# One gathered tile of 96 fetched row by row by ScalarE in the first of three graph convolutions

**Profile.** How to read it: one execution, slowest core, us unless ns; L and a number is a source line. 1 busy time by engine, 2 the same in 40 slices (tenths; PEclk the granted TensorE clock), 3 DMA queues, 4 the chain that set the end, 5 groups by cost and what they waited for, 6 DMA issues and landing times. The chain is left out here.

```text
span 4344.3 us, 105650 instructions
## 1 busy us (share of the span) xinstructions
PE 3204.5 (74%) x18082; PEld 2634.9 (61%) x18082; DVE 2644.6 (61%) x10662; ACT 1467.3 (34%) x4120; POOL 3178.6 (73%) x3366
## 2 busy tenths in 40 slices
PE   5888888888667777777766776767676676767776
PEld 4665566665456666666655666666565565656665
DVE  5888778888766666666654444444443555555555
ACT  4776667666522222222221121111111111111111
POOL 5777777777377777777767777777776777777776
PEclk7878888888778888888877777777777767777777
DMA  6333333333222222222222222222221222222222
GB/s 171 99 98 97 95 98 99 98 95 98 57 71 69 69 69 70 69 69 70 68 56 60 61 60 60 61 60 60 60 61 53 67 67 67 67 67 67 67 67 60
DMA packets 345612, 323.36 MB, mean 74 GB/s; under 512 B 167017, under 2 KB 278581, under 8 KB 345526
## 3 DMA queue, kind: packets, MB, share of 16 engines
q0 software_dynamic: 105344, 215.71, 17.7%
q1 hardware_dynamic: 235220, 105.12, 9.2%
q10 hardware_dynamic: 4962, 1.61, 0.2%
HBM read 289.59 MB, written 32.45 MB: 74 GB/s over the span
## 5 line engine op out<-in xcount | busy, mean ns | idle before, releaser
L783 POOL DMA_INDIRECT rows<-h_tab,idx_stage x2461 | 2334.1, 948 | 800.5 <-issue 676.5
L1356 PE MATMUL bank<-arena,rows 128*128 128x128 f32 x4992 | 1122.7, 340 | 866.3 <-DMA rows<-h_tab,idx_stage 809.4
L1356 PEld LDWEIGHTS bank<-arena,rows 128*128 128x128 f32 x4992 | 811.9, 221 | 1130.6 <-DMA rows<-h_tab,idx_stage 978.0
L1378 PE MATMUL bank<-arena,w_all 128*128 128x128 f32 x4992 | 1002.2, 385 | 2.5 <-ACT arena L1425 2.5
L783 POOL DMA_INDIRECT rows<-q_tab,idx_stage x831 | 798.4, 961 | 259.3 <-issue 230.1
L1378 PEld LDWEIGHTS bank<-arena,w_all 128*128 128x128 f32 x4992 | 963.2, 296 | 6.1 <-ACT arena L1425 3.1
L814 ACT CAST idx_stage<-src_c 128x4 int32 (+1 forms) x832 | 158.9, 191 | 2363.5 <-PE bank L1356 2171.6
L1536 DVE TENSOR_TENSOR acc<-acc,bank 128x16 f32 x2496 | 431.2, 173 | 705.3 <-PE bank L1378 438.5
L1515 DVE TENSOR_SCALAR arena<-iota_row,arena 128x128 f32<-128x128 f32 x1664 | 490.3, 367 | 15.4
L1425 ACT COPY arena<-bank 128x512 f32<-128x512 f32 x624 | 361.4, 579 | 0.0
L916 PE MATMUL bank<-ident,rows 128*128 128x128 f32 x832 | 204.5, 322 | 154.0 <-DMA rows<-q_tab,idx_stage 134.8
(11 more groups left out here) (206 smaller groups left out, 3584.9 us busy)
## 6 DMA issues: line engine op xcount, KB each, us to landing
rows<-h_tab,idx_stage POOLq DMA_INDIRECT x2461
arena<-h_tab SPq DMA_DIRECT2D x2304, 0.5 KB
arena<-h_tab ACTq DMA_DIRECT2D x1792, 0.5 KB
arena<-reset_tab SPq DMA_DIRECT2D x104, 256.0 KB
h_tab<-arena SPq DMA_DIRECT2D x209, 64.0 KB, 2.1
p_ring<-p_tab SPq DMA_DIRECT2D x832, 12.0 KB
arena<-fac_tab SPq DMA_DIRECT2D x832, 0.8 KB
arena<-h_tab SPq DMA_DIRECT2D x208, 64.0 KB
```

The source lines that it names most:

```text
L783: pool.indirect_dma_start(rows[0:n, t, :], None, table, bass.IndirectOffsetOnAxis(ap=idx_stage[0:n, t:t + 1], axis=0)).then_inc(row_landed ...
L1356: last = nc.tensor.matmul(banks[c][:, t * P:(t + 1) * P], rows[:, slot * GROUP + t, :], onehot[:, c, t, :], start=(t == 0), stop=True, ski ...
L1378: last = nc.tensor.matmul(banks[4 + q][:, 0:2 * GROUP * WINDOW].rearrange("p (t n) -> p t n", n=WINDOW), w_here[:, r * P:(r + 1) * P], z_s ...
```

**Old kernel.**

- time, median of 3 runs: 4346.96 us (4345.37 to 4354.27)
- profiled execution: 4345.97 us, span 4344.3 us
- TensorE busy: 3204.5 us, 74%
- GpSimd busy: 3178.6 us, 73%
- VectorE busy: 2644.6 us, 61%
- ScalarE busy: 1467.3 us, 34%
- granted TensorE clock, mean: 0.782
- gathers from the convolutions' tables (line 783): 2461, mean 948 ns

**Reference program.**

```python
def rgcn_conv(x, src, dst, etype, W, root, bias):
    xw = jnp.einsum('nd,rdo->rno', x, W)               # W: [8, 128, 128]
    seg = etype * n + dst
    counts = jax.ops.segment_sum(jnp.ones(src.shape), seg, num_segments=r * n)
    norm = 1.0 / jnp.maximum(counts[seg], 1.0)
    msg = xw[etype, src] * norm[:, None]
    agg = jax.ops.segment_sum(msg, dst, num_segments=n)
    return agg + x @ root + bias
...
res = x @ res_w + res_b
h = jax.nn.relu(rgcn_conv(x, src, dst, edge_type, W1, root1, b1))
h = res + jax.nn.relu(h)
h = jax.nn.relu(rgcn_conv(h, src, dst, edge_type, W2, root2, b2))
h = res + jax.nn.relu(h)
h = jax.nn.relu(rgcn_conv(h, src, dst, edge_type, W3, root3, b3))
h = res + jax.nn.relu(h)
```

**Modification.** The first convolution gets a plan of its own: spells of 24 groups, no rows for SyncE, six a step for ScalarE (22 steps bring 128 rows), seven such tiles in all. TensorE's and ScalarE's loops there turn every 24 groups, the start of the loop comes after 24 steps (16 before), and GpSimd's loop holds 24 groups (four before). SyncE's loop stays at four; it loads the row indices at step 0. The other two convolutions keep their plan.

```diff
-    SPELL = 12
-    FAR_GROUP = SPELL - SLOTS
-    FAR_START = FAR_GROUP + 1
-    FAR_TILES = GROUPS // SPELL - 1
-    FAR_SP, FAR_ACT = 6, 5
+    PLANS = (by_rows(24, 0, 6, GROUPS), by_rows(12, 6, 5, GROUPS), by_rows(12, 6, 5, GROUPS))
...
+def by_rows(spell, sp, act, groups):
+    group = spell - SLOTS
+    assert spell % SLOTS == 0 and spell * (sp + act) >= P and max(sp, act) <= FAR_CELLS // 2
+    return ByRows(spell, sp, act, group, group + 1, groups // spell - 1)
...
+            with pool.Fori(1, plan.tiles) as m:
+                for b in range(turns):
+                    body(m * turns + b, FAR_SLOTS if b == turns - 1 else ())
...
+            pace_sp = (plan.spell, -(-16 // plan.spell), 1) if plan and plan.sp else (SLOTS, LEAD)
+            pace_pe = (plan.spell, -(-16 // plan.spell), 1) if plan else (SLOTS, LEAD)
...
-                    gather_rows(pool, table, z_done, not first)
+                    gather_rows(pool, table, z_done, plan)
...
-                        if not first and active(s, 0, GROUPS):
+                        if plan and active(s, 0, GROUPS):
                             if isinstance(s, int) and s == 0:
                                 load_far_indices(sp)
-                            far_rows(sp, SP, s, k)
+                            if plan.sp:
+                                far_rows(sp, SP, s, k)
...
-                    run_steps(pe, step, GROUPS, 9, *((SLOTS, LEAD) if first else (SPELL, 2, 1)))
+                    run_steps(pe, step, GROUPS, 9, *pace_pe)
...
-                        if not first and k == FAR_START and active(s, 0, GROUPS) and later(s, SPELL):
+                        if plan and k == plan.start and active(s, 0, GROUPS) and later(s, plan.spell):
...
                             act.wait_ge(far_landed, m * (P * 16))
                             nc.scalar.copy(rows[:, 0, :], far).then_inc(far_copied, 1)
-                        if not first and active(s, 0, GROUPS):
+                        if plan and active(s, 0, GROUPS):
                             far_rows(act, ACTE, s, k)
...
                             act.wait_ge(cluster_done, s - 2 - FEWER)
+                            if first and plan:
+                                stand(act)
...
-                    run_steps(act, step, GROUPS, 10, *((SLOTS, LEAD) if first else (SPELL, 2, 1)))
+                    run_steps(act, step, GROUPS, 10, *pace_pe)
```

More of the change, by code:

```diff
@@ L24 @@
+from collections import namedtuple
 from contextlib import ExitStack
@@ L38 @@
 WINDOW = 16
+FAR_CELLS = 16
 GROUP = 4
@@ L46 @@
 EXP_LIMIT = 30.0
+ByRows = namedtuple("ByRows", "spell sp act group start tiles")
+def by_rows(spell, sp, act, groups):
+    group = spell - SLOTS
+    assert spell % SLOTS == 0 and spell * (sp + act) >= P and max(sp, act) <= FAR_CELLS // 2
+    return ByRows(spell, sp, act, group, group + 1, groups // spell - 1)
 def run_steps(engine, step, count, lag, unroll, rounds=2, peeled=0):
@@ L82, in build_gnn @@
     TILES = GROUPS * GROUP
-    SPELL = 12
-    FAR_GROUP = SPELL - SLOTS
-    FAR_START = FAR_GROUP + 1
-    FAR_TILES = GROUPS // SPELL - 1
     FAR_SLOTS = (0,)
-    FAR_SP, FAR_ACT = 6, 5
-    FAR_CELLS = 16
-    assert FAR_GROUP % SLOTS == 0 and (FAR_TILES * SPELL + FAR_GROUP + 1) * GROUP * P <= E
-    assert max(FAR_SP, FAR_ACT) <= FAR_CELLS // 2 and SPELL * FAR_SP + SPELL * FAR_ACT >= P
+    PLANS = (by_rows(24, 0, 6, GROUPS), by_rows(12, 6, 5, GROUPS), by_rows(12, 6, 5, GROUPS))
+    assert len(PLANS) == LAYERS
+    assert all((f.tiles * f.spell + f.group + 1) * GROUP * P <= E for f in PLANS if f)
     BLOCKS = -(-(TILES + GROUP * SLOTS) // P)
@@ L770, in build_gnn, with gather_rows @@
         reset_flat = reset_tab.rearrange("t e -> (t e)")
-        def gather_rows(pool, table, reader_done, by_row=False):
+        def gather_rows(pool, table, reader_done, plan=None):
             def body(i, left_out=()):
@@ L785, in body @@
                                                     ).then_inc(row_landed[t], 16)
-            if not by_row:
+            if plan is None:
                 body(0)
@@ L791, in gather_rows @@
                 return
-            far_body = FAR_GROUP // SLOTS
-            for i in range(SPELL // SLOTS):
+            turns = plan.spell // SLOTS
+            for i in range(turns):
                 body(i)
[L795 to L800, removed]
+            with pool.Fori(1, plan.tiles) as m:
+                for b in range(turns):
+                    body(m * turns + b, FAR_SLOTS if b == turns - 1 else ())
+            for b in range(turns):
+                body(plan.tiles * turns + b, FAR_SLOTS if b == turns - 1 else ())
+            for i in range((plan.tiles + 1) * turns, GROUPS // SLOTS):
                 body(i)
@@ L1212, in build_gnn, with far_tile @@
         far = take([P])
-        far_idx = take([FAR_TILES + 1, SPELL, FAR_CELLS], I32, 1, 16)
+        far_cells = take([max((f.tiles + 1) * f.spell for f in PLANS if f) * FAR_CELLS], I32, 1, 16)
         LEAD = 4
-        def far_tile(s, k):
-            at = (k + SPELL - FAR_START) % SPELL
+        def far_tile(far_plan, s, k):
+            at = (k + far_plan.spell - far_plan.start) % far_plan.spell
             if isinstance(s, int):
-                m = (s + SPELL - FAR_START) // SPELL
-                return at, m if 1 <= m <= FAR_TILES else None
-            return at, (s - k) // SPELL + (1 if k >= FAR_START else 0)
+                m = (s + far_plan.spell - far_plan.start) // far_plan.spell
+                return at, m if 1 <= m <= far_plan.tiles else None
+            return at, (s - k) // far_plan.spell + (1 if k >= far_plan.start else 0)
         def conv_sweep(layer, windows):
@@ L1233, in conv_sweep @@
             END = 13 if final else 12
+            plan = PLANS[layer]
+            far_idx = None if plan is None else far_cells[:, 0:(plan.tiles + 1) * plan.spell * FAR_CELLS].rearrange(
+                "p (m q r) -> p m q r", q=plan.spell, r=FAR_CELLS)
+            pace_sp = (plan.spell, -(-16 // plan.spell), 1) if plan and plan.sp else (SLOTS, LEAD)
+            pace_pe = (plan.spell, -(-16 // plan.spell), 1) if plan else (SLOTS, LEAD)
             def pair_base(engine, g):
@@ L1252, in far_rows @@
             def far_rows(issuer, engine, s, k):
-                at, m = far_tile(s, k)
+                at, m = far_tile(plan, s, k)
                 if m is None:
                     return
-                cell, first_row, n = (0, at * FAR_SP, FAR_SP) if engine == SP else (
-                    FAR_CELLS // 2, SPELL * FAR_SP + at * FAR_ACT, FAR_ACT)
+                cell, first_row, n = (0, at * plan.sp, plan.sp) if engine == SP else (
+                    FAR_CELLS // 2, plan.spell * plan.sp + at * plan.act, plan.act)
                 n = min(n, P - first_row)
@@ L1261, in far_rows @@
                     if isinstance(s, int) and at == 0 and m == 1:
-                        issuer.wait_ge(far_known, 64)
+                        issuer.wait_ge(far_known, 32 * sum(1 for share in (plan.sp, plan.act) if share))
                     _, nodes = nc.values_load_multi_w_load_instructions(
@@ L1271, in load_far_indices @@
             def load_far_indices(sp):
[L1273 to L1280, removed]
+                spell, tiles = plan.spell, plan.tiles
+                whole, here = tiles * spell * GROUP * P, plan.group * GROUP * P
+                for cell, at, n in ((0, here, plan.sp), (FAR_CELLS // 2, here + spell * plan.sp, plan.act)):
+                    if n:
+                        sp.dma_start(far_idx[:, 0:tiles, :, cell:cell + n],
+                                     src[0:whole].rearrange("(a m e) -> a m e", a=1, m=tiles)[:, :, at:at + spell * n]
+                                     .rearrange("a m (q r) -> a m q r", r=n)).then_inc(far_known, 16)
+                        sp.dma_start(far_idx[:, tiles, :, cell:cell + n],
+                                     src[whole + at:whole + at + spell * n].rearrange("(a q r) -> a q r", a=1, r=n)
+                                     ).then_inc(far_known, 16)
             with nc.Block() as block:
@@ L1324, in step @@
                                          h_rows[:, q, :]).then_inc(rows_stored[q], 16)
-                    run_steps(sp, step, GROUPS, END, *((SLOTS, LEAD) if first else (SPELL, 2, 1)))
+                    run_steps(sp, step, GROUPS, END, *pace_sp)
                     for q in range(2):
@@ L1344, in step @@
                             for t in range(GROUP):
-                                if first or slot or t not in FAR_SLOTS:
+                                if plan is None or slot or t not in FAR_SLOTS:
                                     rows_here(pe, j, slot, t)
                                 else:
-                                    u = (k - 3) % SPELL // SLOTS
-                                    m = j // SPELL if isinstance(j, int) else (s - k) // SPELL
-                                    if u == FAR_GROUP // SLOTS and later(m, 1):
```

(11 more changed lines are left out.)

**Outcome.** Change in run time: -0.17%.

| | before | after |
|---|---|---|
| median of 20 runs | 4346.49 us (4342.74 to 4354.27) | 4338.77 us (4334.8 to 4344.53) |
| ratio, 95% interval | | 0.9983 (0.9977 to 0.9989) |
| span of the profiled execution | 4344.3 us | 4336.1 us |
| gathers from the convolutions' tables | 2461 | 2454 |

The kernel became 7.7 us faster by the medians; the ratio says 0.17%, 4.8 to 10 us by its interval. Single runs of either kernel spread over some 10 us, more than the whole effect, so the stage in the trace is the sharper gauge.

What follows compares the result with a forecast made beforehand. The prediction took GpSimd's gathers to bound the first convolution, one every 1.25 us; seven fewer save 8.7 us, so 4347 - 8.7 = 4338.3 us. It forecast 4338.5 us, range 4334 to 4347 us.

Steps and rivals of the forecast that it cites:

- GpSimd's chain of gathers: First convolution: one gather starts every 1.25 us and sets the bound; seven fewer end GpSimd 8.7 us sooner.
- the sum: Whole kernel: 4347 us less 8.7 us for seven gathers in the first convolution, 4338.3 us.
- The period of 24: First convolution's loops: the longer period adds code, not gathers, and was priced at nothing.
- ScalarE's room: First convolution: 6.4 us of row fetching for two steps fits into 7.1 us of ScalarE idle time in 10 us.
- the spare: First convolution, ScalarE: about 0.7 us left in two steps after six row fetches a step.
- the gap between a copy's end and the first fetch: ScalarE: part of the 2.68 us from copy end to last of five issues, taken as about 3.2 us for six.
- The other side: First convolution: ScalarE, loaded over nine tenths, does not fit and its index stage sets the beat; 4380 us, slower 0.10.
- The rival's own price: First convolution: 0.2 us more per group over 208 groups, 42 us less 9 us saved, 4380 us; slower 0.10.
- A loss at the convolution's start: First convolution's start: a little may be lost to index loads ahead of SyncE's side tables and longer straight code; no size.

**Why the prediction was right.**

**The main cause: seven gathers fewer on GpSimd, which sets the beat.** The prediction named GpSimd's chain of gathers as the bound of the first convolution, from a wait list without any pause over 0.3 us, and worked out 7 x 1.25 = 8.7 us. In the trace the gathers of this convolution took 1042.62 us before and 1033.91 us after, 8.71 us less. With the seven gathers left out and nothing fetched in their place they took 1033.39 us and the kernel 4337.49 us; with nine gathers taken away 1031.41 us and 4334.39 us. The whole kernel fell from 4346.49 to 4338.77 us, 7.7 us, where 4338.5 us was predicted; the interval, 4.8 to 10 us, holds the sum. That the whole time agrees to 0.3 us is luck, since single runs spread over some 10 us; what bears the account is the length of the stage.

The Trainium skill says, under "Issuing engines are not separate DMA queues" on the page "DMA: Bandwidth & Descriptors", that DMAs of every issuing engine run on the same 16 DMA engines, so that another issuing engine saves only the sequencer's time. This case agrees as far as its rows go: what was saved is GpSimd's 1.25 us for each gather. The Trainium skill, in the same place, calls that time usually small relative to the DMA itself; here it is not. The DMA queues from 1300 to 2200 us (packets, MB, share of 16 engines), the gathers' queue in the kernel before and the row fetches' queue in the kernel after:

```profile
q0 software_dynamic: 22946, 47.04, 18.3%
```

```profile
q10 hardware_dynamic: 1788, 0.46, 0.2%
```

719 gathers in 900 us took 18.3% of the 16 engines' time, 0.23 us each, against 1.25 us of GpSimd. (The engines' whole share rose from 0.26 to 0.29 with the change, but it was 0.28 with the longer loops alone, where no row was fetched by itself.)

**The period of 24 adds code and no time: right, but not because it is free.** With the longer loops alone the kernel took 4345.74 us against 4345.84, and the gathers 1042.86 us. But with the row fetches in the body each turn of ScalarE's loop from the second on holds a step of about 7.7 us that takes 3.8 us within the body (1701.08 to 1704.86 us); the prediction priced the turn at nothing. It stays hidden because GpSimd works up to four groups (20 us) ahead and ScalarE catches up at 8.69 us for two steps against GpSimd's 10 us.

**ScalarE's room: right that it fits, the spare was mis-sized.** The prediction counted 6.4 us of fetching against 7.1 us idle in two steps, 0.7 us to spare. Measured, two steps take ScalarE 8.69 us with six rows each, 1.3 us under GpSimd's 10 us. The term that was too high is the gap between a copy's end and the first fetch: read as 0.72 us from a step of the second convolution and scaled by six fifths to 0.86 us for every step, where it measured 0.55 us in one step and 0.22 us in the next. The six issues, 2.33 us, came as scaled. How much a further row costs could not be read from this: with seven rows two steps took 10.03 us, with eight 10.18 us, so the seventh row used up the whole spare of 1.3 us and the eighth added 0.15 us.

**The other side exists, two rows further on.** The prediction's rival was a ScalarE that does not fit and sets the beat. With eight rows a step in spells of 16 groups that happened: two steps took 10.18 us, 16 groups 84.25 us against GpSimd's 78.6 us, and the kernel took 4378.27 us, 32 us more, though twelve gathers were gone. The rival's own price, 4380 us, lies close to that by chance: it was worked out for six rows a step, at 0.2 us more a group, and 84.25 us against 78.6 us is 0.35 us a group. With seven rows a step in spells of 20 groups it just fitted: a spell took ScalarE 98.88 us, against 98.6 us of gathers.

**A loss at the convolution's start was feared and is not there.** The index loads stand ahead of SyncE's side tables at the first steps; with them the gathers took 1033.91 us, without them and without the fetches 1033.39 us, and with nine gathers less 1031.41 us where 1031.4 us was worked out. So what they cost is no more than some 0.5 us.

**What to carry to other kernels.**

Where one engine issues work at an unbroken beat (every pause the same 0.3 us, whatever releaser is named), each issue moved off it was worth its full beat here, and the sum can be made from one row. Then price the receiver by the time it needs for a step when it waits for nobody, loop turns included, not by its busy share, and measure that step at the load that it will have: ScalarE's share, which leaves out its DMA issues, was 34% of the span, yet six row fetches a step left 1.3 us in 10 us, seven nothing, and eight were too many. A ring hides a receiver that is late now and then, but one that is late in every period uses up the ring once and after that sets the beat.

**What the runs showed of the hardware.**

In this kernel a turn of ScalarE's loop costs it microseconds once the body holds the row fetches. The DMA queue called instruction, q14, over 1300 to 2200 us (packets, MB, share of 16 engines), first with ScalarE's row fetches in the loop of 24 groups (the kernel after), then with the same loop of 24 without them (the period alone):

```profile
q14 instruction: 54, 0.44, 0.2%
```

```profile
q14 instruction: 7, 0.06, 0.0%
```

From 1437 to 2035 us, where ScalarE is inside its loop in both, it is 37 packets, 0.30 MB, with the fetches and none without them.

With the fetches in the body ScalarE's first fetch of a turn comes 4.4 us after the copy before it (1431.92 to 1436.31 us), against 0.55 us within the body (1701.76 to 1702.31 us). In each of five such gaps at a turn one or two packets of q14 moved, and in seven stretches of 4.4 us taken within the bodies none, though other packets come within the body too. In the kernel with eight rows, where ScalarE sets the beat, the turn makes up about 84.25 - 8 x 10.18 = 2.8 us in 16 groups. That these microseconds are the loading of the body's code anew is what these rows suggest; no run took the turn away alone.
